# b2's term by one matmul, gb in the gatings, five expert sums by accumulating DMAs, with casting DMAs and the router on GpSimd

## The chip, the cores and the metric

One Trainium2 chip, all 8 NeuronCores. Each core runs the same program on its own 512 tokens. The metric is the device time in microseconds of the slowest core, as the median of several runs.

## The reference

```python
mod = silu(c) @ wmod                      # six vectors of 128 per batch: sa, ca, ga, sb, cb, gb
ga, gb = sign(.) * max(abs(.), 0.25)      # for both
h = layernorm(x) * (1 + ca) + sa
x = x + ga * attention(h, k, v)           # one head, 512 keys, D = 128
h = layernorm(x) * (1 + cb) + sb
logits = h @ Wr + br                      # E = 8 experts
weights = softmax over the top two logits, 0 elsewhere
out_e = gelu(h @ W1[e] + b1[e]) @ W2[e] + b2[e]     # H = 512
x = x + gb * sum_e weights[:, e] * out_e
```

All is float32. All eight experts are computed for all tokens.

## The kernel before

Each core holds 512 tokens as four tiles of 128. The attention part works on tokens in partitions; from the second normalization on, activations are transposed, with the 128 features in partitions and the 512 tokens along the free axis (GT = 512). Five engines have their own instruction lists, written out by hand in `adaln_block`, and are joined by semaphores. An engine executes its list in order, so an instruction that waits holds all that stand behind it.

**Products in two parts.** A float32 matmul is made from rounded numbers: `whi` is a weight rounded to float32r, `wlo` the rest of it, and likewise `h2hi`/`h2lo` for the input and `sphi`/`splo` for the hidden units. Each product takes three matmuls (lo*hi, hi*lo, hi*hi). `up(e)` (lines 372, 373, 376) makes the four chunks of 128 hidden units of expert e: 12 matmuls. `down(e)` (lines 407 to 409) contracts them again: 12 more of 512 columns, or 24 of 256 columns for experts 0, 1 and 7, which are done by halves.

**Who prepares what.** The weights of an expert arrive in `wraw` by one DMA of 512 KB each. `whi` is made by DVE for experts 0 and 1 (`hi_w`, line 628), by ACT for 2 to 7 (`hi_w`, line 462). `wlo` is made by POOL for experts 0 and 1 (`split_w`, line 254) and by DVE for the others (`low_w`, line 740), in two parts: part 0 for `up`, part 1 for `down`. ACT evaluates gelu on each chunk (line 504) and rounds two chunks at a time (`round_units`, line 511); DVE takes the rest (`rest_units`, line 723). For experts 0 and 1 DVE rounds as well (line 716).

**The router.** PE makes the logits (line 361); DVE adds br, takes the maxima, the differences `dlt` and the mask `keep` (lines 751 to 760); ACT takes tanh(dlt/2) as `th` (line 529); DVE makes exp from it as (1 + th) / (1 - th), the sums and the weights `wgt` (lines 772 to 790), between its rounding work for experts 0 and 1. PE transposes them (`turn_gates`, line 367), DVE copies them to `gT` (line 796), SP writes `gT` to HBM and reads it back eight times, each row broadcast to all partitions (`gbc`, line 223).

**The sum over experts.** `gate(e)` (line 729) makes (out_e + b2[e]) * weights[e] in `msk[e % 2]` (expert 0: in `acc`), and `add(e)` (line 735) adds it to `acc`, both on DVE. `gate` of expert e frees the PSUM bank that `down(e + 3)` writes. At the end `x2T + gb * acc` is made (line 839), the weights of expert 7 having been scaled by gb on ACT (line 516), then expert 7 is gated in two halves (line 843), added (line 849) and stored (line 226). gb itself is made on DVE in three steps between router steps (lines 763, 766, 770, 783).

The order of DVE at the end is

```python
gate(4); add(4); rest_units(7, 0); gate(5); rest_units(7, 1); add(5)
gate(last - 1); add(last - 1)            # last = 7
```

and PE does `up(1,1)`, half of `down(0)`, `up(2)`, the other half, `turn_gates`, `down(1)`, and then `up(e+1)`, `down(e)` for e from 2 to 6, and `down(7)`.

## Time and profile before

| | |
|---|---|
| median of 3 runs | 79.99 us (79.9 to 79.99) |
| the profiled execution's own time | 79.57 us |
| its span, slowest core (core 1) | 78.0 us |
| spans of the eight cores | 77.5 to 78.0 us |
| mean granted TensorE clock, core 1 | 0.990 of full speed |
| instructions | 1486 |

The profile shows one execution, on its slowest core. The span runs from the first to the last instruction; the profiled execution took 1.57 us more than it. The time is that of the whole launch, and the rows give starts and durations inside the span. Consecutive instructions of an engine overlap a little in the records, so that the distance between starts tells more than the duration.

### The profile page before, as it was taken

The page shows a single profiled execution, that of the slowest core. Times are in us where ns is not written, and L with a number is a line of the kernel's source. Part 1 is how long each engine was busy: PE and PEld are TensorE (multiplying, and loading weights), DVE is VectorE, ACT ScalarE, POOL GpSimd, SP SyncE. Part 2 cuts the span into 40 slices and gives each one's busy share as a digit, 9 for nine tenths or more (in the row PEclk, how much of TensorE's full clock was granted, in tenths as well). Part 3 has the DMA queues.
Part 4 walks back from the last instruction along what each step waited for, and adds up shares of the span by engine and source line. Part 5 has one row for each costly group of instructions (what it writes and reads, how often), then busy time and mean ns, then how long its engine had stood idle before and what let it go on. Part 6 is the DMA issues. An engine that isn't in the chain of part 4 may idle for free.

```text
span 78.0 us, 1486 instructions; the slowest of 8 cores (77.5 to 78.0 us)
## 1 busy us (share of the span) xinstructions
PE 65.7 (84%) x375; PEld 55.0 (70%) x375; DVE 59.6 (76%) x132; ACT 51.1 (66%) x83; POOL 9.3 (12%) x16
## 2 busy tenths in 40 slices
...
GB/s 0 209 190 224 308 305 300 359 347 311 244 21 0 4 0 0 0 0 8 4 8 59 146 309 153 275 133 0 8 0 0 0 0 4 0 0 0 0 0 135
DMA packets 3479, 7.93 MB, mean 102 GB/s; under 512 B 392, under 2 KB 904, under 8 KB 3472
## 3 DMA queue, kind: packets, MB, share of 16 engines
...
HBM read 7.57 MB, written 0.28 MB: 101 GB/s over the span
## 4 chain that ended last, share of the span: by engine, by line
PE 53%; DVE 17%; issue 11%; DMA 7%; ACT 5%; DVEq 2%; SPq 1%; POOL 1%; ACTq 0%; POOLq 0%
PE ps L372 10%; PE ps L376 9%; PE ps L373 9%; DMA k_sb<-k 7%; PE ps L407 6%; PE ps L408 6%; PE ps L409 6%; PE ps L306 4%; ACT gel L504 3%; DVE whi L628 2%; DVE acc L735 2%; DVE x_sb L656 2%; DVE splo L723 2%; PE ps L273 1%; ACT sphi L511 1%
## 5 line engine op out<-in xcount | busy, mean ns | idle before, releaser
L504 ACT ACTIVATE gel<-ps,late_sb 128x512 f32<-128x512 f32 (+1 forms) x40 | 21.3, 601 | 4.3 <-PE ps L376 2.5
L723 DVE TENSOR_TENSOR splo<-gel,sphi 128x1024 fp32r<-128x1024 f32 x16 | 19.6, 1222 | 5.1 <-ACT sphi L511 4.9
L372 PE MATMUL ps<-h2hi,wlo 128*128 128x512 f32 (+1 forms) x40 | 14.3, 364 | 1.8 <-ACT gel L504 0.9
L407 PE MATMUL ps<-sphi,wlo 128*128 128x256 f32 (+1 forms) x44 | 14.9, 338 | 0.4 <-DVE msk L729 0.4
L408 PE MATMUL ps<-splo,whi 128*128 128x256 f32 (+1 forms) x44 | 14.6, 332 | 0.0
L409 PE MATMUL ps<-sphi,whi 128*128 128x256 f32 (+1 forms) x44 | 14.6, 331 | 0.0
L511 ACT ACTIVATE sphi<-gel 128x1024 fp32r<-128x1024 f32 x12 | 12.7, 1062 | 1.9 <-PE ps L409 0.3
L373 PE MATMUL ps<-h2hi,whi 128*128 128x512 f32 (+1 forms) x40 | 13.7, 349 | 0.0
L376 PE MATMUL ps<-h2lo,whi 128*128 128x512 f32 (+1 forms) x40 | 13.1, 351 | 0.3 <-DVE h2lo L689 0.3
L372 PEld LDWEIGHTS ps<-h2hi,wlo 128*128 128x128 f32 x40 | 7.5, 188 | 3.6 <-issue 2.6
L407 PEld LDWEIGHTS ps<-sphi,wlo 128*128 128x128 f32 x44 | 8.3, 189 | 1.9 <-issue 1.0
L408 PEld LDWEIGHTS ps<-splo,whi 128*128 128x128 f32 x44 | 8.3, 189 | 0.8
L409 PEld LDWEIGHTS ps<-sphi,whi 128*128 128x128 f32 x44 | 8.3, 189 | 0.8
L373 PEld LDWEIGHTS ps<-h2hi,whi 128*128 128x128 f32 x40 | 7.5, 188 | 1.0
L376 PEld LDWEIGHTS ps<-h2lo,whi 128*128 128x128 f32 x40 | 7.1, 188 | 1.6 <-issue 0.5
L740 DVE TENSOR_TENSOR wlo<-wraw,whi 128x512 fp32r<-128x512 f32 x12 | 8.1, 680 | 0.0
L254 POOL TENSOR_TENSOR wlo<-wraw,whi 128x512 fp32r<-128x512 f32 x4 | 5.3, 1318 | 9.9 <-DVE whi L628 7.9
L462 ACT ACTIVATE whi<-wraw 128x1024 fp32r<-128x1024 f32 x6 | 6.3, 1048 | 0.0
L269 PE MATMUL ps<-ident 128*128 128x128 f32 x22 | 4.2, 364 | 1.9 <-POOL ident L234 1.9
L269 PEld LDWEIGHTS ps<-ident 128*128 128x128 f32 x22 | 4.0, 277 | 1.9 <-issue 1.9
L324 PE MATMUL ps<-vg,gel 128*128 128x128 f32 x32 | 4.2, 281 | 1.0 <-ACT gel L480 1.0
L324 PEld LDWEIGHTS ps<-vg,gel 128*128 128x128 f32 x32 | 3.8, 191 | 1.3 <-issue 1.3
...
## 6 DMA issues: line engine op xcount, KB each, us to landing
...
gbc<-gates SPq DMA_DIRECT2D x8, 256.0 KB, 6.9
...
x_sb<-x ACTq DMA_DIRECT2D x1, 256.0 KB, 3.4
k_sb<-k SPq DMA_DIRECT2D x1, 256.0 KB, 5.4
late_sb<-late SPq DMA_DIRECT2D x1, 256.0 KB, 5.7
...
```

The lines of the kernel that those rows point to most:

```text
L269: pe.matmul(to[:, 0:P], ident[:, :], ident[:, :], start=True, stop=True)
L324: mm = pe.matmul(ps_av[t][:, 0:D], pt[:, t, tile(j)], vg[:, j, :], start=(j == 0), stop=(j == KC - 1))
L372: pe.matmul(ps_u[j][:, c], wlo[:, e, tile(j)], h2hi[:, c], start=True, stop=False)
L373: pe.matmul(ps_u[j][:, c], whi[:, e, tile(j)], h2hi[:, c], start=False, stop=False)
L376: pe.matmul(ps_u[j][:, c], whi[:, e, tile(j)], h2lo[:, c], start=False, stop=True).then_inc(s["u_ready"], 1)
L407: pe.matmul(to[:, c], lo, sphi[:, e % 2, j, c], start=(j == 0), stop=False)
L408: pe.matmul(to[:, c], hi, splo[:, e % 2, j, c], start=False, stop=False)
L409: mm = pe.matmul(to[:, c], hi, sphi[:, e % 2, j, c], start=False, stop=(j == HC - 1))
L504: act.activation(gel[:, e % 2, j, c], ps_u[j][:, c], ACT.Gelu, bias=b1c[:, n:n + 1]).then_inc(s["gel_ready"], 1)
L511: act.activation(split_part(sphi, e, part), split_part(gel, e, part), ACT.Copy).then_inc(s["sp_hi_act"], 1)
L723: dve.tensor_tensor(split_part(splo, e, part), split_part(gel, e, part), split_part(sphi, e, part).bitcast(F32), ALU.subtract).then_inc(s[ ...
L740: dve.tensor_tensor(wlo[:, e, c], wraw[:, e, c], whi[:, e, c].bitcast(F32), ALU.subtract).then_inc(s["w_lo_dve"], 1)
```

## The change

- A new input `b2rows` (b2 as 8 rows of 128) is loaded by ACT's queue, 4 KB, behind x. b2.T leaves the `late` input.
- The sum of b2[e] * weights[e] is one float32 matmul of `b2r` (8 x 128) and `gT` (8 x 512) on PE, after `down(1)`. DVE's `base()` makes x2T + gb * (that) before `gate(0)`.
- `gate(e)` is now out_e * gb * weights[e]; all of the sum goes to `x2T`. For experts 0 to 4 the addition is a DMA from `msk` to `x2T` that accumulates, issued by POOL, one after another; experts 5 and 6 are added by DVE. ACT's scaling of the last weights, `acc`, and DVE's last step with gb are gone.
- `whi` of experts 3 to 7 comes by DMAs from HBM that cast to float32r, issued by POOL behind its last `split_w`. ACT's `hi_w` remains for expert 2; expert 1's is made by ACT in two parts in place of DVE.
- POOL makes gb from `mod2_copied` on (five steps) and the router's steps between `th` and `wgt`, but for the two reciprocals, which DVE makes.
- ACT loads the gelu table after the last `probs_T`, and takes tanh ahead of expert 1's last four gelus. PE does `turn_gates` ahead of the second half of `down(0)`. DVE's order around these is changed.

```diff
+    HI_BY_DMA = 3
+    ADD_BY_DMA = 5
...
+        LOW_DVE_ORDER = [(2, 0), (3, 0), (2, 1), (3, 1)] + [(e, part) for e in range(4, E) for part in range(2)]
...
     def split_w(e, part):
-        pool.wait_ge(s["w_hi_dve"], e + 1)
+        if e == 0:
+            pool.wait_ge(s["w_hi_dve"], 1)
+        else:
+            pool.wait_ge(s["w_hi_one"], part + 1)
         pool.wait_ge(w_in[e], 16)
         c = slice(part * H, (part + 1) * H)
         pool.tensor_tensor(wlo[:, e, c], wraw[:, e, c], whi[:, e, c].bitcast(F32), ALU.subtract).then_inc(s["w_lo_pool"], 1)
+
+    pool.wait_ge(s["mod2_copied"], 1)
+    pool.tensor_scalar(gsgn[:, 0:1], mod[:, GB:GB + 1], 0.0, 2.0, ALU.is_ge, ALU.mult).then_inc(s["mod2_step"], 1)
+    pool.wait_ge(s["mod2_step"], 1)
+    pool.tensor_scalar(gsgn[:, 0:1], gsgn[:, 0:1], -1.0, None, ALU.add).then_inc(s["mod2_step"], 1)
+    pool.wait_ge(s["mod2_step"], 2)
+    pool.tensor_tensor(gsgn[:, 1:2], gsgn[:, 0:1], mod[:, GB:GB + 1], ALU.mult).then_inc(s["mod2_step"], 1)
+    pool.wait_ge(s["mod2_step"], 3)
+    pool.tensor_scalar(gsgn[:, 1:2], gsgn[:, 1:2], 0.25, None, ALU.max).then_inc(s["mod2_step"], 1)
+    pool.wait_ge(s["mod2_step"], 4)
+    pool.tensor_tensor(mod[:, GB:GB + 1], gsgn[:, 0:1], gsgn[:, 1:2], ALU.mult).then_inc(s["gb_ready"], 1)
 
     split_w(0, 0)
...
+    for e in range(HI_BY_DMA, E):
+        pool.dma_start(whi[:, e, :], w[e]).then_inc(whi_in[e], 16)
+
+    pool.wait_ge(s["th_ready"], 1)
+    pool.tensor_scalar(den[:, :, :], th[:, :, :], -1.0, 1.0, ALU.mult, ALU.add).then_inc(s["den_ready"], 1)
+    pool.tensor_scalar(num[:, :, :], th[:, :, :], 1.0, None, ALU.add).then_inc(s["num_ready"], 1)
+    pool.wait_ge(s["num_ready"], 1)
+    pool.wait_ge(s["keep_ready"], 1)
+    pool.tensor_tensor(ex[:, :, :], num[:, :, :], keep[:, :, :], ALU.mult).then_inc(s["ex_ready"], 1)
+    pool.wait_ge(s["rden_ready"], 1)
+    pool.wait_ge(s["ex_ready"], 1)
+    pool.tensor_tensor(em[:, :, :], ex[:, :, :], rden[:, :, :], ALU.mult).then_inc(s["em_ready"], 1)
+    pool.wait_ge(s["em_ready"], 1)
+    pool.tensor_tensor(pair[:, :, :], em[:, :, 0:E // 2], em[:, :, E // 2:E], ALU.add).then_inc(s["esum_step"], 1)
+    pool.wait_ge(s["esum_step"], 1)
+    pool.tensor_tensor(pair[:, :, 0:2], pair[:, :, 0:2], pair[:, :, 2:4], ALU.add).then_inc(s["esum_step"], 1)
+    pool.wait_ge(s["esum_step"], 2)
+    pool.tensor_tensor(esum[:, :], pair[:, :, 0], pair[:, :, 1], ALU.add).then_inc(s["esum_ready"], 1)
+    pool.wait_ge(s["einv_ready"], 1)
+    pool.tensor_tensor(wgt[:, :, :], em[:, :, :], einv[:, :].unsqueeze(2).to_broadcast([P, TT, E]),
+                       ALU.mult).then_inc(s["wgt_ready"], 1)
+
+    pool.wait_ge(s["based"], 1)
+    for e in range(ADD_BY_DMA):
+        pool.wait_ge(s["gated"], e + 1)
+        if e > 0:
+            pool.wait_ge(s["added_dma"], 16 * e)
+        pool.dma_start(x2T[:, :], msk[:, e % NMSK, :], accum_op=ALU.add).then_inc(s["added_dma"], 16)
...
     up(2)
+    turn_gates()
     down(0, ps_o[0], half(1), part=1).then_inc(s["o_ready"], 1)
-    turn_gates()
     for h in range(2):
         mm = down(1, ps_o[1], half(h), part=h)
     mm.then_inc(s["o_ready"], 1)
+    pe.wait_ge(b2_in, 16)
+    pe.wait_ge(s["gT_ready"], 1)
+    pe.matmul(ps_x[:, :], b2r[:, :], gT[:, :], start=True, stop=True).then_inc(s["bias_ps"], 1)
...
+    act.dma_start(b2r[:, :], b2rows).then_inc(b2_in, 16)
...
     exps(3)
-    table(ACT.Gelu, 1)
+    hi_w_part(1, 0)
     probs_T(2)
     probs_T(3)
+    table(ACT.Gelu, 1)
+    hi_w_part(1, 1)
...
-    for e, h in EARLY_ORDER[1:]:
-        for j in range(HC):
-            gelu(e, j, h)
+    for j in range(HC):
+        gelu(1, j, 0)
+    for j in range(HC):
+        gelu(0, j, 1)
     act.wait_ge(s["dlt_ready"], 1)
     act.activation(th[:, :, :], dlt[:, :, :], ACT.Tanh, scale=0.5).then_inc(s["th_ready"], 1)
+    for j in range(HC):
+        gelu(1, j, 1)
     gelu(2, 0)
     gelu(2, 1)
-    hi_w(3)
...
-    hi_w(4)
...
-        if e + 2 < E:
-            hi_w(e + 2)
-        if e == E - 2:
-            scale_last_gates()
...
-    dve.tensor_copy(gsgn[:, 1:2], ps_mod2[:, GB:GB + 1]).then_inc(s["mod2_copied"], 1)
+    dve.tensor_copy(mod[:, GB:GB + 1], ps_mod2[:, GB:GB + 1]).then_inc(s["mod2_copied"], 1)
...
-    hi_w(0)
+    dve.wait_ge(w_in[0], 16)
+    dve.tensor_copy(whi[:, 0, :], wraw[:, 0, :]).then_inc(s["w_hi_dve"], 1)
     maxima(3)
-    hi_w(1)
...
     def gate(e):
         dve.wait_ge(s["o_ready"], e + 1)
         dve.wait_ge(gbc_in[e], 16)
-        dve.scalar_tensor_tensor(out=acc[:, :] if e == 0 else msk[:, e % NMSK, :], in0=ps_o[e % NO][:, :],
-                                 scalar=b2c[:, e:e + 1], in1=gbc[:, e, :],
-                                 op0=ALU.add, op1=ALU.mult).then_inc(s["gated"], 1)
+        dve.wait_ge(s["gb_ready"], 1)
+        if e == ADD_BY_DMA + 1:
+            dve.wait_ge(s["added_dma"], 16 * ADD_BY_DMA)
+        elif 2 <= e <= ADD_BY_DMA:
+            dve.wait_ge(s["added_dma"], 16 * (e - 1))
+        dve.scalar_tensor_tensor(out=msk[:, e % NMSK, :], in0=ps_o[e % NO][:, :], scalar=mod[:, GB:GB + 1],
+                                 in1=gbc[:, e, :], op0=ALU.mult, op1=ALU.mult).then_inc(s["gated"], 1)
 
     def add(e):
         dve.wait_ge(s["gated"], e + 1)
-        dve.tensor_tensor(acc[:, :], acc[:, :], msk[:, e % NMSK, :], ALU.add).then_inc(s["added"], 1)
+        if e == ADD_BY_DMA:
+            dve.wait_ge(s["added_dma"], 16 * ADD_BY_DMA)
+        else:
+            dve.wait_ge(s["added"], e - ADD_BY_DMA)
+        dve.tensor_tensor(x2T[:, :], x2T[:, :], msk[:, e % NMSK, :], ALU.add).then_inc(s["added"], 1)
+
+    def base():
+        dve.wait_ge(s["bias_ps"], 1)
+        dve.wait_ge(s["acc_ready"], 1)
+        dve.wait_ge(s["gb_ready"], 1)
+        dve.scalar_tensor_tensor(out=x2T[:, :], in0=ps_x[:, :], scalar=mod[:, GB:GB + 1], in1=x2T[:, :],
+                                 op0=ALU.mult, op1=ALU.add).then_inc(s["based"], 1)
...
     def low_w(e, part):
-        dve.wait_ge(s["w_hi_act"], e - LOW_POOL + 1)
+        if e < HI_BY_DMA:
+            dve.wait_ge(s["w_hi_act"], e - LOW_POOL + 1)
+        else:
+            dve.wait_ge(w_in[e], 16)
+            dve.wait_ge(whi_in[e], 16)
...
     rest_units(0, 0)
     round_units(1, 0)
-    rest_units(1, 0)
 
...
                       ALU.is_ge).then_inc(s["keep_ready"], 1)
-    dve.wait_ge(s["mod2_copied"], 1)
-    dve.tensor_scalar(gsgn[:, 0:1], gsgn[:, 1:2], 0.0, 2.0, ALU.is_ge, ALU.mult).then_inc(s["mod2_step"], 1)
-    round_units(0, 1)
-    dve.wait_ge(s["mod2_step"], 1)
-    dve.scalar_tensor_tensor(out=gsgn[:, 1:2], in0=gsgn[:, 0:1], scalar=-1.0, in1=gsgn[:, 1:2],
-                             op0=ALU.add, op1=ALU.mult).then_inc(s["mod2_step"], 1)
-    rest_units(0, 1)
-    dve.wait_ge(s["mod2_step"], 2)
-    dve.tensor_scalar(gsgn[:, 1:2], gsgn[:, 1:2], 0.25, None, ALU.max).then_inc(s["mod2_step"], 1)
-    dve.wait_ge(s["th_ready"], 1)
-    dve.tensor_scalar(den[:, :, :], th[:, :, :], -1.0, 1.0, ALU.mult, ALU.add).then_inc(s["den_ready"], 1)
-    dve.wait_ge(s["keep_ready"], 1)
-    dve.scalar_tensor_tensor(out=ex[:, :, :], in0=th[:, :, :], scalar=1.0, in1=keep[:, :, :],
-                             op0=ALU.add, op1=ALU.mult).then_inc(s["ex_ready"], 1)
+    rest_units(1, 0)
     dve.wait_ge(s["den_ready"], 1)
     dve.reciprocal(rden[:, :, :], den[:, :, :]).then_inc(s["rden_ready"], 1)
-    dve.wait_ge(s["ex_ready"], 1)
-    dve.wait_ge(s["rden_ready"], 1)
-    dve.tensor_tensor(em[:, :, :], ex[:, :, :], rden[:, :, :], ALU.mult).then_inc(s["em_ready"], 1)
-    round_units(1, 1)
-    dve.wait_ge(s["mod2_step"], 3)
-    dve.scalar_tensor_tensor(out=mod[:, GB:GB + 1], in0=gsgn[:, 0:1], scalar=-1.0, in1=gsgn[:, 1:2],
-                             op0=ALU.add, op1=ALU.mult).then_inc(s["mod2_ready"], 1)
-    dve.wait_ge(s["em_ready"], 1)
-    dve.tensor_reduce(esum[:, :], em[:, :, :], AX_X, ALU.add).then_inc(s["esum_ready"], 1)
+    round_units(0, 1)
+    rest_units(0, 1)
     dve.wait_ge(s["esum_ready"], 1)
     dve.reciprocal(einv[:, :], esum[:, :]).then_inc(s["einv_ready"], 1)
-    dve.wait_ge(s["einv_ready"], 1)
-    dve.tensor_tensor(wgt[:, :, :], em[:, :, :], einv[:, :].unsqueeze(2).to_broadcast([P, TT, E]),
-                      ALU.mult).then_inc(s["wgt_ready"], 1)
-
+    round_units(1, 1)
     rest_units(1, 1)
-    low_w(2, 1)
     dve.wait_ge(s["gT_ps"], 1)
     dve.tensor_copy(gT[:, :], ps_x[0:E, :]).then_inc(s["gT_ready"], 1)
+    low_w(3, 0)
     rest_units(2, 0)
-    low_w(3, 0)
+    low_w(2, 1)
     rest_units(2, 1)
     low_w(3, 1)
     low_w(4, 0)
     rest_units(3, 0)
     low_w(4, 1)
     rest_units(3, 1)
+    base()
     gate(0)
     low_w(5, 0)
     rest_units(4, 0)
-    gate(1)
     low_w(5, 1)
     rest_units(4, 1)
+    gate(1)
     low_w(6, 0)
-    add(1)
     rest_units(5, 0)
-    gate(2)
     low_w(6, 1)
     rest_units(5, 1)
-    add(2)
+    gate(2)
     low_w(7, 0)
-    gate(3)
     rest_units(6, 0)
     low_w(7, 1)
-    add(3)
+    gate(3)
     rest_units(6, 1)
     gate(4)
-    add(4)
     rest_units(7, 0)
     gate(5)
+    add(5)
     rest_units(7, 1)
-    add(5)
 
 
     last = E - 1
     gate(last - 1)
     add(last - 1)
-    dve.wait_ge(s["gbc_ready"], 1)
-    dve.wait_ge(s["added"], last - 1)
-    dve.wait_ge(s["acc_ready"], 1)
-    dve.wait_ge(s["mod2_ready"], 2)
-    dve.scalar_tensor_tensor(out=x2T[:, :], in0=acc[:, :], scalar=mod[:, GB:GB + 1], in1=x2T[:, :],
-                             op0=ALU.mult, op1=ALU.add).then_inc(s["based"], 1)
+    dve.wait_ge(gbc_in[last], 16)
     for i in range(2):
         dve.wait_ge(s["last_o"], i + 1)
         dve.scalar_tensor_tensor(out=msk[:, last % NMSK, half(i)], in0=ps_last[i][:, half(i)],
-                                 scalar=b2c[:, last:last + 1], in1=gbc[:, last, half(i)],
-                                 op0=ALU.add, op1=ALU.mult).then_inc(s["last_gated"], 1)
-    dve.wait_ge(s["based"], 1)
+                                 scalar=mod[:, GB:GB + 1], in1=gbc[:, last, half(i)],
+                                 op0=ALU.mult, op1=ALU.mult).then_inc(s["last_gated"], 1)
+    dve.wait_ge(s["added"], last - ADD_BY_DMA)
     for i in range(2):
         dve.wait_ge(s["last_gated"], i + 1)
         dve.tensor_tensor(outT[:, half(i)], x2T[:, half(i)], msk[:, last % NMSK, half(i)],
...
```

## Rows read from the trace of the kernel before

**Rows 1.** The page: busy us, share of span and instructions of each engine
```profile
...
PE 65.7 (84%) x375; PEld 55.0 (70%) x375; DVE 59.6 (76%) x132; ACT 51.1 (66%) x83; POOL 9.3 (12%) x16
...
```

**Rows 2.** Windows: one of five us in the expert stage: busy (and instructions), clock, DMA share, GB/s
```profile
...
55.00:60.00 5.00, 5.00 (x24) 4.05 (x23) 4.15 (x6) 4.71 (x7) 0.00 (x0) 1.00 0.01 3
...
```

**Rows 3.** Timeline of PE, 32 to 73 us: start, duration, instruction, idle before it
```profile
...
35.72 0.28 PE L407 MATMUL ps<-sphi,wlo 128*128 128x256 f32 x1
...
37.17 0.60 PE L367 MATMUL ps<-ident,wgt 128*8 128x128 f32 x4
...
41.34 0.47 PE L372 MATMUL ps<-h2hi,wlo 128*128 128x512 f32 x1 [0.71 <-DVE wlo L740]
...
69.74 0.36 PE L407 MATMUL ps<-sphi,wlo 128*128 128x256 f32 x1 [0.38 <-DVE msk L729]
...
72.62 0.28 PE L409 MATMUL ps<-sphi,whi 128*128 128x256 f32 x1
```

**Rows 4.** Timeline of DVE, the tail, same columns
```profile
...
69.86 1.23 DVE L723 TENSOR_TENSOR splo<-gel,sphi 128x1024 fp32r<-128x1024 f32 x1 [0.48 <-ACT sphi L511]
71.00 0.69 DVE L735 TENSOR_TENSOR acc<-acc,msk 128x512 f32<-128x512 f32 x1
71.61 0.74 DVE L729 SCALAR_TENSOR_TENSOR msk<-ps,late_sb,gbc 128x512 f32<-128x512 f32 x1
...
73.39 0.75 DVE L839 SCALAR_TENSOR_TENSOR x2T<-acc,mod,x2T 128x512 f32<-128x512 f32 x1 [0.24 <-DVE acc L735]
...
74.84 0.75 DVE L849 TENSOR_TENSOR outT<-x2T,msk 128x256 f32<-128x256 f32 x2
```

**Rows 5.** Timelines of DVE, POOL and ACT, 14 to 21 us
```profile
...
14.40 0.69 DVE L628 CAST whi<-wraw 128x1024 fp32r<-128x1024 f32 x1
...
15.61 1.50 DVE L628 CAST whi<-wraw 128x1024 fp32r<-128x1024 f32 x1
...
20.26 0.60 DVE L675 TENSOR_SCALAR xh<-x_sb,mv,rstd 128x128 f32<-128x128 f32 x2 [0.84 <-POOL rstd L244]
...
15.29 1.27 POOL L254 TENSOR_TENSOR wlo<-wraw,whi 128x512 fp32r<-128x512 f32 x1 [7.10 <-DVE whi L628]
...
19.46 0.69 POOL L244 TENSOR_TENSOR rstd<-veps,mhalf 128x2 f32<-128x2 f32 x1 [0.89 <-DVE veps L670]
...
16.58 1.28 ACT L452 ACT_TABLE_LOAD   x1
...
```

**Rows 6.** Groups by form: busy us, mean ns of one, idle before
```profile
...
L723 DVE TENSOR_TENSOR splo<-gel,sphi 128x1024 fp32r<-128x1024 f32 x16 | 19.6, 1222 | 5.1 <-ACT sphi L511 4.9
L504 ACT ACTIVATE gel<-ps,late_sb 128x512 f32<-128x512 f32 x24 | 15.1, 677 | 2.1 <-DVE splo L723 1.9 <-PE ps L376 0.2
L511 ACT ACTIVATE sphi<-gel 128x1024 fp32r<-128x1024 f32 x12 | 12.7, 1062 | 1.9 <-PE ps L409 0.3
...
L740 DVE TENSOR_TENSOR wlo<-wraw,whi 128x512 fp32r<-128x512 f32 x12 | 8.1, 680 | 0.0
...
L462 ACT ACTIVATE whi<-wraw 128x1024 fp32r<-128x1024 f32 x6 | 6.3, 1048 | 0.0
...
L306 PE MATMUL ps<-kT,ht 128*128 128x512 f32 x8 | 4.2, 612 | 0.3 <-DVE kT L611 0.3
...
```

**Rows 7.** Timeline of DVE: the router's first step
```profile
...
31.72 0.18 DVE L751 TENSOR_TENSOR lg<-ps,late_sb 128x32 f32<-128x32 f32 x1
```

**Rows 8.** GB/s in 40 slices; DMA issues (KB, us to landing); SP's waits; SP's time to issue wraw (ns, min/median/max)
```profile
...
GB/s 0 209 190 224 308 305 300 359 347 311 244 21 0 4 0 0 0 0 8 4 8 59 146 309 153 275 133 0 8 0 0 0 0 4 0 0 0 0 0 135
...
gbc<-gates SPq DMA_DIRECT2D x8, 256.0 KB, 6.9
...
x_sb<-x ACTq DMA_DIRECT2D x1, 256.0 KB, 3.4
...
SPq L221 <- DMA gates<-gT: 1.2, 1, 1.2
...
L217 SPq DMA_DIRECT2D wraw<-w x8: 429/664/782, 3.4 to 8.2; - x8
...
```

More of the change, by code:

```diff
@@ L18, with adaln_block @@
 FILL_START, FILL_NORM = 9, 2
-def adaln_block(nc, first, x, wm_first, k, late, w, gates, out):
+def adaln_block(nc, first, x, wm_first, k, late, b2rows, w, gates, out):
     _, TT, D = x.shape
@@ L42, in adaln_block @@
     B1_COL = V_COL + KC * D
-    B2_COL = B1_COL + E * HC
-    WR_COL = B2_COL + E
+    WR_COL = B1_COL + E * HC
     BR_COL = WR_COL + E
@@ L111, in adaln_block @@
         rden = sb("rden", [P, TT, E])
+        num = sb("num", [P, TT, E])
+        pair = sb("pair", [P, TT, E // 2])
         ex = sb("ex", [P, TT, E])
@@ L117, in adaln_block @@
         gT = sb("gT", [E, GT])
+        b2r = sb("b2r", [E, D])
         gbc = sb("gbc", [P, E, GT])
@@ L158, in adaln_block @@
         first_in, x_in, wm_first_in, k_in = map(sem, ("first_in", "x_in", "wm_first_in", "k_in"))
-        wm_in, late_in = map(sem, ("wm_in", "late_in"))
+        wm_in, late_in, b2_in = map(sem, ("wm_in", "late_in", "b2_in"))
         w_in = [sem(f"w_in{e}") for e in range(E)]
+        whi_in = {e: sem(f"whi_in{e}") for e in range(HI_BY_DMA, E)}
         gbc_in = [sem(f"gbc_in{e}") for e in range(E)]
         gates_out = sem("gates_out")
-        names = """zeroed ident_ready cexp c1 crec sil_ready mod_ps mod_ready mod2_copied mod2_step mod2_ready
+        names = """zeroed ident_ready cexp c1 crec sil_ready mod_ps mod_ready mod2_copied mod2_step gb_ready mod2_ready
             ga_ps ga_step ga_ready k_stat k_aggr k_var k_rstd xkh_ready kfac_ps kfac_ready kraw_ps kraw_ready kcols_ps kT_ready
@@ L200, in wait_low @@
             else:
-                eng.wait_ge(s["w_lo_dve"], 2 * (e - LOW_POOL) + part + 1)
+                eng.wait_ge(s["w_lo_dve"], LOW_DVE_ORDER.index((e, part)) + 1)
         def split_part(t, e, part):
```

21 lines of the change are left out of this document (8 added, 13 removed).

## The prediction, made before the change was run

> **What bounds the kernel now.** I read the page first, for the engines' shares [rows 1]: PE is the busiest, 65.7 us of 78.0, but DVE and ACT have 59.6 and 51.1. The windows of the expert stage say who is full [rows 2]: from 55 to 60 us PE is busy throughout and ACT for 4.71 of 5 us, DVE for 4.15, POOL not at all. The timeline of PE puts the stage in order [rows 3]. `up(3)` starts at 41.34 after a wait for `wlo` of 0.71 us; from there `up(3)` to `up(7)` and `down(2)` to `down(6)`, 120 matmuls of 512 columns, run with no gap to 69.2, 27.9 us or 0.232 each, at full clock. `down(7)` is 24 matmuls of 256 columns: it starts at 69.74, 0.38 us late, and its last ends at 72.9, so 0.12 us each and some 0.1 of waiting. Then the timeline of DVE tells what ends the span [rows 4]: its last rest is done at 71.0, and add(5), gate(6), add(6), the step with gb (73.39) and two half gates follow, so that the output steps start at 74.84, 1.9 us after PE was done. So three things bound the end: how early `up(3)` starts (U below), 30.8 us of matmuls (27.9 + 2.9), and DVE's tail. From 74.84 to the end of the span are 3.16 us of additions and stores that the change leaves alone.
>
> **Expert 1's rounding leaves DVE.** DVE casts expert 0's weights in 0.69 us at 14.40, but expert 1's in 1.50 at 15.61 [rows 5]. The second overlaps POOL's `split_w` of 15.29 to 16.56: it got on only when POOL was done. This is what the Trainium skill's page "SBUF — State Buffer" says under "Who interferes with whom": DVE and GpSimd share one port pair, and the one that comes first holds it for its whole instruction. Now ACT makes the two halves. The first, half of 1.05 us [rows 6], stands where the table load of 1.28 us stood (16.58) and ends at 17.15; POOL's `split_w(1,0)` (1.27) ends at 18.45, and `root`, then 0.69, at 19.2 in place of 20.15. DVE has done its statistics by then, since its 1.4 us cast is gone. The table load now lies between 18.3 and 19.8, where ACT had nothing; the second half ends just as `input2_T` is wanted. DVE's normalization starts at 19.25, not 20.26: **1.0 us earlier**, and POOL, PE and ACT follow it up to `up(2)`. POOL's five steps for gb are of the smallest kind and lie before 15.29, where POOL was idle. The 4 KB of b2 are wanted 25 us after they are asked for: nothing.
>
> **The router on POOL.** By that shift `up(2)` ends at 34.7 instead of 35.72 [rows 3], and the next on PE is now `turn_gates`, which waits for `wgt`. DVE's `rest_units(1,0)` moves behind the router's head, so tanh comes at 30.5 to 30.75 (the head began at 31.72 [rows 7]; 1.0 and a rest of 1.14 earlier it can begin at 29.6). From there I place the steps with the port held. DVE's rests read two operands from SBUF and take 1.22 us [rows 6]; `rest_units(1,0)` holds the port until 31.75, so that `den` comes at 31.95; the reciprocal and the cast run to 33.0, `rest_units(0,1)` to 34.3, and in the gaps POOL gets one or two of its steps done. The rest of them, at 0.2 each, as DVE's step of that size takes 0.18 [rows 7], give the sums at 35.1, the reciprocal at 35.3, and `wgt` behind the next cast at **36.1**. PE has waited 1.4 us. Behind it stand turn_gates (0.36), 12 halves of `down(0)` (1.44), 24 of `down(1)` (2.88), and b2's matmul: a float32 one of 512 columns takes two records of 0.51 to 0.52 from start to start in the scores (eight records of `L306` for four products [rows 6]), 1.03. Sum: **U = 41.8**, 0.5 later than now. The old gap of 0.71 goes, since `low_w(3,0)` stands before `rest_units(2,0)`. If the port costs nothing, `wgt` is there by 34.7 and U = 40.5. If `wgt` also misses the gap ahead of `rest_units(1,1)`, it comes at 37.3 and U = 43.0. Between the ends I take the held port, since the 1.50 us row shows it.
>
> **The casting DMAs.** They take 5 x 1.05 us from ACT [rows 6], which was busy for 4.71 of 5 us [rows 2] and now has a fifth of each expert's 5.57 us free. It no longer runs level with PE: that removes the 0.5 us that `down(7)` lost to gate(5), which stood behind a rest that waited for ACT [rows 3]. But POOL must have issued all five before it begins on the router: it is free of `split_w` at 25.1 and wanted at 30.8, 1.14 us each. SP takes 0.43 to 0.78 us to issue one of the same size [rows 8]; POOL's price is not shown. With 1.0 each they are hidden; I take that. Their 2.6 MB have from 26 to 37 us for the first of them, in an idle stretch. Where the issue takes longer, each us past 1.14, times five, moves U. The five sums, had they all stayed on DVE, would have cost it 3 us, but DVE had idle time there; what counts is the tail.
>
> **The tail and the accumulating DMAs.** Behind the last rest now come gate(6) (0.84 from start to start [rows 4]), add(6) (0.6) and the two half gates (0.42 each): 2.3 us, before 3.84. If nothing else holds them, the outputs start at the later of PE's end plus 0.5 and this: the rest at U + 29.15, so U + 31.45, and the span is U + 34.6. But add(5) stands in front of that rest and waits for all five DMAs. They are serial, and the last two decide. gate(3) stands behind `rest_units(6,0)`. `up(6)`'s second chunk ends at U + 18.2; gelu (0.65) and rounding (1.05) [rows 6] bring U + 20.0; rest (1.15), `low_w(7,1)` (0.6) and the gate (0.7) end at **U + 22.5**. gate(4) is done at U + 24.4, so with a latency L over 1.9 us its DMA starts when the previous one lands and lands itself at U + 22.5 + 2L. DVE could do add(5) from U + 27.4, and 0.1 to 0.2 us late costs nothing, so **L = 2.5 us is free**, and every 0.1 above costs 0.2. Past that: add 0.6, rest 1.15, 2.3: outputs at U + 26.55 + 2L, span U + 29.7 + 2L.
> No row has an accumulating DMA. Below stands 2.05: gates' 16 KB take 1.2 us [rows 8], and 256 KB at the 309 GB/s reached while `gbc` is read [rows 8] 0.85. Above stands 6.9, that of `gbc`, eight in a queue, and nearer 3.4, that of x's 256 KB. Two streams must be read, which gives 1.2 + 1.7 = **2.9**, and I take it. Span: 41.8 + 29.7 + 5.8 = **77.3, 0.7 less than 78.0**.
> The Trainium skill ("DMA: Bandwidth & Descriptors", "Anatomy of one DMA — SWDGE (gpsimd) path") fits such a transfer as 2.0 us plus its bytes over 436 GB/s; by this estimate L would be 2.6 and the saving 1.3 us.
>
> **The sum.** The profiled execution took 79.57 us, 1.57 over its span; less 0.7 that is 78.9. The median of the runs is 0.42 above that execution: **79.3**.
>
> **The rivals.**
> *A. The DMAs are cheap or the port is free.* With L of 2.6 or less the end is PE's and DVE's own: U + 34.6 to 34.9, 76.4 to 76.7, 78.4 to 78.7 as a median; with U = 40.5 and L = 2.9, 76.0, or 78.0. For it: POOL is idle [rows 2], and small steps slip between rests. Against it: the 1.50 us cast.
> *B. Slower: add(5) waits.* The point from which it decides is 29.7 + 2L + 41.8 = 78.0, L = 3.25. x's 256 KB already took 3.4 [rows 8], with one stream only, and POOL's issue comes on top. L = 4.2 gives 79.9, or **81.9**. PE then stands still before the second half of `down(7)`.
> *C. Slower: POOL's queue is late.* With 1.8 us for each casting DMA POOL is free at 34.1, `den` comes 2.3 us late and so does U: 79.6, or 81.6. All of the expert stage moves.
> *D. It moves nothing,* the 1.0 us won at the start being eaten by PE's wait and the tail by add(5): L near 3.2.
>
> **Chances.** Forecast (faster by 0.3 to 1.2) 0.33, A 0.20, B 0.30, C 0.10, D 0.07. 0.2%, or 0.16 us, is about what a measurement of this kernel can tell from no change. So faster 0.53, same 0.07, slower 0.40. The range goes from 77.8 (U = 40.5, L = 2.8) to 82.0 (B with L = 4.2, C). The forecast's own is 78.7 to 79.7.
>
> **What would show it.** Right: DVE's normalization at 19.3; PE idle for some 1.4 us before turn_gates, with POOL's `wgt` as the releaser; `up(3)` at 41.8; one accumulating DMA in 2.9 us from gate to semaphore; a wait of DVE before add(5) of up to 1 us, and outputs at 74.1. ACT's share falls by 5 us, POOL's rises. Wrong: a wait for `whi` before a `low_w`; `den` far behind `th`, with POOL still issuing (C); add(5) waiting over 2 us (B); no wait there at all (A); or a lower granted clock of PE after its new wait.

## The result and the profile after

The changed kernel takes **84.78 us** (the kernel before 79.94 beside it), 6.1% more: ratio 1.0608, 95% interval 1.0583 to 1.0633. Some executions of any kernel here have one or more cores that run some per cent longer: the medians count them, the ratios and intervals leave them out. The forecast was 79.3. The profiled execution took 84.71 us, its span is 83.1 us on core 5; the span of before was 78.0.

The page of the changed kernel first, the row that answers to [rows 1]:

```profile
...
PE 69.8 (84%) x377; PEld 57.2 (69%) x377; DVE 55.6 (67%) x118; ACT 47.8 (58%) x79; POOL 21.8 (26%) x39
...
```

DVE and ACT have less to do than before, by 4.0 and 3.3 us; POOL has 12.5 more. That is what the change was to bring, and the span is 5.1 us longer. The busy shares say nothing of why.

The timeline of POOL in the expert stage (start, duration, instruction, idle before it and what ended it):

```profile
...
51.70 0.94 POOL L310 DMA_DIRECT2D x2T<-msk  x1 [15.32 <-DVE msk L780]
...
62.92 0.86 POOL L310 DMA_DIRECT2D x2T<-msk  x1 [5.36 <-DVE msk L780]
66.75 0.86 POOL L310 DMA_DIRECT2D x2T<-msk  x1 [2.98 <-DMA x2T<-msk]
71.11 0.86 POOL L310 DMA_DIRECT2D x2T<-msk  x1 [3.49 <-DMA x2T<-msk]
```

The last two accumulating DMAs are issued 3.8 and 4.4 us after the ones ahead of them. POOL is idle for 3.0 and 3.5 us before them: it waits until the previous sum has landed. (Before the fourth it would have waited nearly as long for gate(3), which is done at 66.1, just as the third lands; before the fifth it waits for the landing alone.) What stands behind, in the timeline of DVE, which answers to [rows 4]:

```profile
...
65.41 0.75 DVE L780 SCALAR_TENSOR_TENSOR msk<-ps,mod,gbc 128x512 f32<-128x512 f32 x1
...
70.70 0.75 DVE L780 SCALAR_TENSOR_TENSOR msk<-ps,mod,gbc 128x512 f32<-128x512 f32 x1
74.53 0.69 DVE L789 TENSOR_TENSOR x2T<-x2T,msk 128x512 f32<-128x512 f32 x1 [3.08 <-DMA x2T<-msk]
75.14 1.22 DVE L769 TENSOR_TENSOR splo<-gel,sphi 128x1024 fp32r<-128x1024 f32 x1
...
79.50 0.48 DVE L876 SCALAR_TENSOR_TENSOR msk<-ps,mod,gbc 128x256 f32<-128x256 f32 x1 [0.80 <-PE ps L456]
79.90 0.75 DVE L882 TENSOR_TENSOR outT<-x2T,msk 128x256 f32<-128x256 f32 x2
```

gate(3) is done at 66.1. add(5) would have been possible from 71.4 and starts at 74.53, when the fifth DMA has landed. The rest of expert 7 stands behind it, to 76.3, though ACT had rounded its input at 71.8. PE waits for that rest (timeline of PE, answering to [rows 3]):

```profile
...
36.53 0.60 PE L414 MATMUL ps<-ident,wgt 128*8 128x128 f32 x4 [1.50 <-POOL wgt L302]
...
41.33 1.12 PE L482 MATMUL ps<-gT,b2r 8*128 8x512 f32 x2
42.38 0.50 PE L419 MATMUL ps<-h2hi,wlo 128*128 128x512 f32 x1
...
51.47 0.47 PE L454 MATMUL ps<-sphi,wlo 128*128 128x512 f32 x1 [0.42 <-DVE msk L780]
...
71.81 0.36 PE L454 MATMUL ps<-sphi,wlo 128*128 128x256 f32 x1 [0.49 <-DVE msk L780]
...
76.50 0.55 PE L454 MATMUL ps<-sphi,wlo 128*128 128x256 f32 x1 [3.07 <-DVE splo L769]
...
77.27 0.41 PE L454 MATMUL ps<-sphi,wlo 128*128 128x256 f32 x1
...
```

Four places are to be seen. Before `turn_gates` PE is idle for 1.50 us, for `wgt` of POOL; b2's matmul takes the 1.05 us from 41.33 on, and `up(3)` starts at 42.38, 1.0 us later than before. At 51.47 PE waits 0.42 us for gate(0). At 76.50 it has stood for 3.07 us, and the twelve matmuls that follow are 0.21 us apart and not 0.12. The windows of the last 8 us say why, here on core 5 (busy time and instructions of PE, its weight loads, DVE, ACT, POOL; granted clock; DMA share; GB/s):

```profile
...
75.00:80.00 5.00, 2.90 (x12) 2.63 (x12) 3.69 (x7) 0.00 (x0) 0.00 (x0) 0.66 0.00 0
...
```

The same windows on core 7:

```profile
...
75.00:80.00 5.00, 1.62 (x12) 1.45 (x12) 4.16 (x8) 0.00 (x0) 0.00 (x0) 1.00 0.02 6
...
```

On core 5 the granted clock was 0.66 of full speed in that stretch: from 76 to 78 us it was 0.50, the lower of the two levels of 2.4 and 1.2 GHz. The other cores but one had 0.64 to 0.74. On core 7 it stayed at 1.00 after the same wait (3.09 us), and core 7 has the shortest span, 81.8 us.

The start of the expert part is read from DVE, against [rows 5]:

```profile
...
14.35 0.68 DVE L690 CAST whi<-wraw 128x1024 fp32r<-128x1024 f32 x1
...
19.49 0.60 DVE L721 TENSOR_SCALAR xh<-x_sb,mv,rstd 128x128 f32<-128x128 f32 x2 [0.90 <-POOL rstd L249]
...
```

From the cast of expert 0's weights to the second normalization there are 5.14 us, where there were 5.86 (14.40 to 20.26): the start gained 0.7 us.

### The profile page after: what moved, and what is told of

The parts are those of the page before. It is cut to its first block, busy times and chain, and to the rows that moved or that the text cites. A ratio compares the mean times of both kernels' runs of the same rounds, so it can differ in the third digit from the quotient of the medians.

```text
span 83.1 us, 1526 instructions; the slowest of 8 cores (81.8 to 83.1 us)
## 1 busy us (share of the span) xinstructions
PE 69.8 (84%) x377; PEld 57.2 (69%) x377; DVE 55.6 (67%) x118; ACT 47.8 (58%) x79; POOL 21.8 (26%) x39
## 4 chain that ended last, share of the span: by engine, by line
PE 40%; issue 15%; DVE 13%; DMA 13%; ACT 7%; POOL 6%; DVEq 2%; POOLq 0%; ACTq 0%
DMA x2T<-msk 13%; PE ps L316 5%; PE ps L353 5%; PE ps L454 5%; PE ps L456 4%; PE ps L455 4%; ACT gel L562 4%; PE ps L320 3%; PE ps L419 3%; PE ps L423 3%; ACT sphi L569 3%; PE ps L420 2%; PE ps L371 2%; DVE splo L769 2%; DVE msk L780 2%
## 5 line engine op out<-in xcount | busy, mean ns | idle before, releaser
L562 ACT ACTIVATE gel<-ps,late_sb 128x512 f32<-128x512 f32 (+1 forms) x40 | 21.9, 600 | 8.7 <-PE ps L423 7.4
L454 PE MATMUL ps<-sphi,wlo 128*128 128x256 f32 (+1 forms) x44 | 15.5, 353 | 4.0 <-DVE splo L769 3.1
L455 PE MATMUL ps<-splo,whi 128*128 128x256 f32 (+1 forms) x44 | 15.2, 344 | 0.0
L456 PE MATMUL ps<-sphi,whi 128*128 128x256 f32 (+1 forms) x44 | 15.2, 344 | 0.0
L454 PEld LDWEIGHTS ps<-sphi,wlo 128*128 128x128 f32 x44 | 8.8, 200 | 6.0 <-issue 5.1
L310 POOL DMA_DIRECT2D x2T<-msk x5 | 4.4, 877 | 31.2 <-DVE msk L780 24.7
L456 PEld LDWEIGHTS ps<-sphi,whi 128*128 128x128 f32 x44 | 8.8, 201 | 0.9
L455 PEld LDWEIGHTS ps<-splo,whi 128*128 128x128 f32 x44 | 8.9, 202 | 0.8
L316 PE MATMUL ps<-ident 128*128 128x128 f32 x22 | 4.8, 400 | 1.9 <-POOL ident L239 1.9
L780 DVE SCALAR_TENSOR_TENSOR msk<-ps,mod,gbc 128x512 f32<-128x512 f32 x7 | 5.2, 744 | 0.0
```

Source lines behind the costliest of these rows:

```text
L316: pe.matmul(to[:, 0:P], ident[:, :], ident[:, :], start=True, stop=True)
L454: pe.matmul(to[:, c], lo, sphi[:, e % 2, j, c], start=(j == 0), stop=False)
L455: pe.matmul(to[:, c], hi, splo[:, e % 2, j, c], start=False, stop=False)
L456: mm = pe.matmul(to[:, c], hi, sphi[:, e % 2, j, c], start=False, stop=(j == HC - 1))
L562: act.activation(gel[:, e % 2, j, c], ps_u[j][:, c], ACT.Gelu, bias=b1c[:, n:n + 1]).then_inc(s["gel_ready"], 1)
L780: dve.scalar_tensor_tensor(out=msk[:, e % NMSK, :], in0=ps_o[e % NO][:, :], scalar=mod[:, GB:GB + 1], in1=gbc[:, e, :], op0=ALU.mult, op1= ...
```

## The experiments

The theory after the result: the chain of five accumulating DMAs is slower than I had it, add(5) waits for it, and the work for expert 7 stands behind add(5); PE's clock falls on top. The rivals: the router on GpSimd and b2's matmul, which make the stage start late, or a slower stage throughout.

**e1: all sums on DVE.**

```diff
-    ADD_BY_DMA = 5
+    ADD_BY_DMA = 0
...
                 rest_units(6, 1)
+                add(3)
                 gate(4)
+                add(4)
                 rest_units(7, 0)
```

(and add(0) to add(2) each behind the next `low_w`.)

> The changed kernel with all seven expert sums on DVE and no accumulating DMA; everything else of the change stays. Theory (the serial DMAs hold add(5), and with it the rest and PE behind it): the 3.1 us wait of DVE and of PE at the end goes, PE keeps its full clock to the end, and the outputs start about 31.5 us after up(3) starts (42.4), so a span near 77.2 and a time near 79.0. Rival (the router on GpSimd and b2's matmul, which make up(3) 1.0 us later, and a slower expert stage are the cause): the time stays above 82.

80.7 us, ratio 1.0118 (1.0067 to 1.0169). 4.1 us of the 4.8 are gone, so the accumulating DMAs, with what stands behind them, are the cause of most of the loss. But the forecast of 79.0 was 1.7 us too low: what is left of the change is still slower than the kernel before, so that the late start of the stage, the first rival, has its part (e5 and e10 give its size). The timeline of DVE on core 2 shows where:

```profile
...
69.70 1.23 DVE L769 TENSOR_TENSOR splo<-gel,sphi 128x1024 fp32r<-128x1024 f32 x1
...
71.77 0.69 DVE L787 TENSOR_TENSOR x2T<-x2T,msk 128x512 f32<-128x512 f32 x1 [0.17 <-DVE msk L778]
72.38 1.22 DVE L769 TENSOR_TENSOR splo<-gel,sphi 128x1024 fp32r<-128x1024 f32 x1
...
75.90 0.75 DVE L885 TENSOR_TENSOR outT<-x2T,msk 128x256 f32<-128x256 f32 x2
```

DVE works with no pause here; add(5) stands ahead of the last rest again and PE still waits 0.48 us for gate(5). Outputs at 75.9, where the forecast had 73.9.

**e2: add(5) behind the last rest.** The DMAs stay.

```diff
                 gate(5)
-                add(5)
                 rest_units(7, 1)
+                add(5)
```

> The changed kernel with add(5) placed behind rest_units(7, 1); the DMAs are as they were. Theory (it is what stands behind the waiting add that costs): the rest of expert 7 is made at 71.9 as soon as ACT has rounded, PE goes on at 73.2 with no stop of 3 us, at full clock; add(5) still waits until 74.5, then gate(6), add(6) and the last gates follow, outputs at 77.6, span 80.8, time 82.4. Rival (the DMAs' landing alone sets the end): no more than 0.5 us gained, 84.3.

82.22 us, ratio 1.0318 (1.0281 to 1.0355); span 80.5. The forecast was 82.4 and 80.8. DVE on core 4:

```profile
...
71.96 1.22 DVE L769 TENSOR_TENSOR splo<-gel,sphi 128x1024 fp32r<-128x1024 f32 x1 [0.47 <-ACT sphi L569]
74.48 0.69 DVE L789 TENSOR_TENSOR x2T<-x2T,msk 128x512 f32<-128x512 f32 x1 [1.29 <-DMA x2T<-msk]
...
77.40 0.75 DVE L882 TENSOR_TENSOR outT<-x2T,msk 128x256 f32<-128x256 f32 x2
```

The DMA lands when it did, at 74.5, and add(5) waits 1.29 us. Only its place in DVE's list has changed, and 2.6 us are gone: more than half of the loss was in what stood behind the wait. From add(5) to the outputs there are 2.9 us in place of 5.4. The rest, 1.1 us from start to start, is no longer among them, and PE, which now stands for 0.1 us only, makes its last twelve matmuls 0.12 us apart, which is worth the other 1.3.

**e3: PE is kept busy in its wait.**

```diff
+                fill(12, ps_u[0])
                 for i in range(2):
                     down(E - 1, ps_last[i], half(i), range(HB, HC)).then_inc(s["last_o"], 1)
```

> The changed kernel with 12 matmuls of the identity into a free PSUM bank ahead of the last 12 matmuls, so that PE works while it waits for add(5). Theory (PE's granted clock falls because it stood still for 3 us): the last 12 matmuls take 0.12 us each and not 0.21, the granted clock is 1.00 to the end on every core, and the time falls by about 1.2 us to 83.5. Rival (the clock falls for another reason): 0.21 us each again and 84.8.

PE on core 1:

```profile
...
73.49 2.84 PE L316 MATMUL ps<-ident 128*128 128x128 f32 x24
76.56 0.36 PE L454 MATMUL ps<-sphi,wlo 128*128 128x256 f32 x1 [0.23 <-DVE splo L770]
...
76.99 0.28 PE L454 MATMUL ps<-sphi,wlo 128*128 128x256 f32 x1
...
```

The twelve fills are done in 2.84 us, the wait is 0.23, and the granted clock is 1.00 from 75 to 80 us on all eight cores; from the first L454 to the next are 0.43 us, where it was 0.77 in the changed kernel (76.50 to 77.27). The span of the slowest core is 81.7, 1.4 us less. So the fall of the clock came from PE's standing still. But the time is 84.54 us (ratio 1.0619, 1.0552 to 1.0686): no gain. In all four executions of e3 the time is 2.45 to 2.7 us over the longest span; elsewhere here it is 1.5 to 1.6, but for e9, where five of six have 1.8 to 1.9. I did not find what those 1.0 us outside of the span are. So e3 shows what the low clock costs inside the span only. In e2, where PE does not stand still either, the time fell by as much as the span.

**e4: plain copies in place of the accumulating ones.** Left out: the sums of experts 0 to 4 and b2's term. **e11: accumulating DMAs of half the columns.** Left out: the other half of these sums.

```diff
-                    pool.dma_start(x2T[:, :], msk[:, e % NMSK, :], accum_op=ALU.add)
+                    pool.dma_start(x2T[:, :], msk[:, e % NMSK, :])                            # e4
+                    pool.dma_start(x2T[:, 0:HALF], msk[:, e % NMSK, 0:HALF], accum_op=ALU.add)  # e11
```

> The changed kernel with its five DMAs from msk to x2T as plain copies of the same size on the same queue; the sums of experts 0 to 4 and b2's term are thereby left out. Theory (reading the destination and adding costs about a third of a DMA's 3.8 us from issue to issue): 2.6 to 3.0 us from issue to the next issue, add(5) waits 2 us less, and the time falls by some 2.5 us or more. Rival (the price is the fixed one of a DMA issued by GpSimd, whatever it does): 3.8 us again, and no change in time.

> The changed kernel with accumulating DMAs of 256 of the 512 columns (128 KB); the other half of the sums of experts 0 to 4 is left out. Theory (most of a DMA's price is fixed): 0.86 us to issue again, landing 2.8 us after the issue starts where 256 KB take 3.4, and 3.4 us from issue to issue; time about 83.4. Rival (it goes by bytes): landing in 1.9 us, 2.5 from issue to issue, and add(5) hardly waits.

The DMA issues of e4 (KB, median us to landing):

```profile
...
x2T<-msk POOLq DMA_DIRECT2D x5, 256.0 KB, 2.4
...
```

The same view of e11:

```profile
...
x2T<-msk POOLq DMA_DIRECT2D x5, 128.0 KB, 2.8
...
```

POOL's last two issues in e4, in its timeline:

```profile
...
68.34 0.54 POOL L310 DMA_DIRECT2D x2T<-msk  x1 [3.31 <-DVE msk L780]
71.35 0.54 POOL L310 DMA_DIRECT2D x2T<-msk  x1 [2.47 <-DMA x2T<-msk]
```

And the last in e11:

```profile
...
70.31 0.86 POOL L310 DMA_DIRECT2D x2T<-msk  x1 [2.86 <-DMA x2T<-msk]
```

Of the changed kernel's own DMAs the tile view says 3.3, 3.4 and 3.9 us from the start of the issue to the landing (least, median, most). A plain copy of the same 256 KB takes 2.4 us and 3.0 from issue to issue, an accumulating one of 128 KB 2.8 and 3.7. So the addition costs 1.0 us to landing, 0.3 of it in POOL's time to issue (0.86 against 0.54), and halving the bytes saves 0.6: by an estimate from these two sizes, 2.2 of the 3.4 us do not go by bytes. DVE's wait before add(5) falls from 3.08 to 0.75 us in e4 and to 1.82 in e11. The single times are 82.47 and 82.21 us. e4's holds one core that is behind the others from its first load on (80.9 us beside 79.1 on the median one), so it says less than its rows. e11's is 1.2 us less than expected. The clock is the reason: after the shorter wait of PE (1.82 us) it was 1.00 from 74 to 79 us on seven of the eight cores. Only on core 3, the slowest, it fell, to a mean of 0.71. I had counted on the low clock in all of them.

**e5: `turn_gates` back behind the second half of `down(0)`.** The DMAs stay.

```diff
                 up(2)
-                turn_gates()
                 down(0, ps_o[0], half(1), part=1).then_inc(s["o_ready"], 1)
+                turn_gates()
```

> The changed kernel with turn_gates back behind the second half of down(0); the accumulating DMAs stay. Theory (the 1.5 us for which PE waits for wgt are due to the place of turn_gates, since 12 matmuls, 1.44 us, could be done in that time): up(3) starts at 40.9 in place of 42.4, everything behind it, the DMAs too, comes 1.4 us earlier, time 83.3. Rival (wgt is only the first of several late steps; the copy of gT and the rests behind it are late too): up(3) gains less than 0.5 us, time 84.3 or more.

83.35 us, ratio 1.0450 (1.0405 to 1.0495), span 81.5. On core 3 `turn_gates` runs at 36.55 with no wait, `up(3)` starts at 40.96 and add(5) at 73.14, both 1.4 us earlier, as expected. PE had lost 1.4 us for nothing but the order of two of its steps.

**e6: the two together.** All sums on DVE, `turn_gates` back, and

```diff
                 low_w(4, 0)
+                base()
                 rest_units(3, 0)
...
                 gate(4)
+                gate(5)
                 rest_units(7, 0)
-                gate(5)
+                add(4)
                 add(5)
                 rest_units(7, 1)
```

**e7** is e6 with ADD_BY_DMA = 3, **e8** is e6 with HI_BY_DMA = 8 and `hi_w(3)` to `hi_w(7)` on ACT at the places of the kernel before.

> All sums on DVE, turn_gates back, base() made before rest_units(3, 0), gate(5) ahead of rest_units(7, 0), add(4) and add(5) between the two rests of expert 7. Theory: up(3) at 40.9, no wait of 0.4 us of PE for gate(0) nor of 0.5 for gate(5), outputs at 73.4, span 76.6, time 78.4: faster than the kernel before by 1.5 us or more. Rival (casting DMAs and the router on GpSimd slow the expert stage in a way not seen so far): no better than the kernel before, 79.6 or more.

> The same as e6, but the sums of experts 0, 1 and 2 by accumulating DMAs. Theory (such a DMA takes 4 us from gate to landing and costs nothing while a whole expert of 5.6 us lies before the next wait): the last one is issued some 61 us in and has landed at 65, when DVE asks for it; within 0.3 us of e6. Rival (the DMAs themselves slow DVE, or GpSimd's issue does): 0.5 us or more slower than e6.

> The same as e6, but whi of experts 3 to 7 made by ACT as in the kernel before, with no casting DMA. Theory (ACT's five casts of 1.05 us made it run level with PE, so that gelu and the rounding of expert 7 came late): 0.5 to 1.0 us slower than e6, about 79.2. Rival (the casts on ACT were hidden): the same as e6 within 0.2 us.

| | median us | ratio to before | 95% interval |
|---|---|---|---|
| e6 | 78.50 | 0.9844 | 0.9810 to 0.9878 |
| e7 | 78.39 | 0.9848 | 0.9808 to 0.9888 |
| e8 | 78.31 | 0.9826 | 0.9794 to 0.9858 |

All three beat both kernels, e6 the kernel before by 1.6%. e6's time is the one expected (78.4), though its gain is 1.2 us and not the 1.5 expected, as the kernel before took 79.67 beside it. How the gain over e1 divides between the order of DVE's steps and `turn_gates` is known only for the second, by e5. The timeline of DVE in e6, on core 6:

```profile
...
68.90 1.48 DVE L789 TENSOR_TENSOR x2T<-x2T,msk 128x512 f32<-128x512 f32 x2
70.30 1.22 DVE L769 TENSOR_TENSOR splo<-gel,sphi 128x1024 fp32r<-128x1024 f32 x1
...
73.82 0.75 DVE L887 TENSOR_TENSOR outT<-x2T,msk 128x256 f32<-128x256 f32 x2
```

And that of PE on the same core:

```profile
...
40.20 1.12 PE L482 MATMUL ps<-gT,b2r 8*128 8x512 f32 x2
41.25 0.50 PE L419 MATMUL ps<-h2hi,wlo 128*128 128x512 f32 x1
...
```

PE has no wait left for gate(0) or gate(5) there. e7 is the same as e6 within the intervals: three accumulating DMAs, some 5.6 us apart, are neither a gain nor a loss. e8 is the same too, and its PE does not wait for gate(5) either: my theory of the casts, that ACT's five of them had made expert 7 late, is refuted for this order of DVE's steps. They were hidden on ACT, and taking 5 us from it brought nothing.

**e9: the router back on DVE; e10: no matmul of b2** (its term is left out, and `base()` is a plain copy of `x2T` onto itself). Both start from e6.

```diff
                 rest_units(0, 1)
-                dve.wait_ge(s["esum_ready"], 1)
+                ...                              # e9: den, ex, rden, em, esum, einv, wgt, as before the change
...
-                pe.matmul(ps_x[:, :], b2r[:, :], gT[:, :], start=True, stop=True).then_inc(s["bias_ps"], 1)   # e10
```

> e6 (all sums on DVE, turn_gates back, reordered) with the router's steps between th and wgt back on DVE, behind rest_units(0, 1). Theory (beside DVE's rests GpSimd's steps take 0.6 to 0.8 us each where they take 0.2 on DVE, so the move gained nothing): wgt is there 0.5 to 1.2 us earlier, but is hidden behind down(0) since turn_gates went back; within 0.3 us of e6. Rival (GpSimd's router relieved DVE, which has the rests to do): 0.5 us or more slower than e6.

> e6 without b2's matmul; base() copies x2T onto itself, so b2's term is left out of the result. Theory (PE is full from there on, so the matmul costs its 1.05 us): up(3) starts 1.05 us earlier and the time falls by 0.9 to 1.1 us to 77.5. Rival (DVE's and ACT's steps for expert 7 set the end): under 0.4 us.

e9 is inconclusive by its time: 0.9895, 0.9818 to 0.9972, an interval that holds e6's. In the trace seven of its eight cores have spans of 75.8 to 76.5 us, e6's 76.1 to 76.8, so nothing is lost without GpSimd. DVE's steps in e9, in its timeline on core 0:

```profile
...
34.00 0.18 DVE L811 TENSOR_SCALAR den<-th 128x32 f32<-128x32 f32 x1
...
35.62 0.19 DVE L825 TENSOR_TENSOR wgt<-em,einv 128x32 f32<-128x32 f32 x1
...
```

And GpSimd's in the changed kernel:

```profile
...
31.08 0.83 POOL L287 TENSOR_SCALAR den<-th 128x32 f32<-128x32 f32 x1 [2.65 <-ACT th L583]
...
32.40 0.61 POOL L291 TENSOR_TENSOR ex<-num,keep 128x32 f32<-128x32 f32 x1 [0.21 <-DVE rden L828]
33.52 0.82 POOL L294 TENSOR_TENSOR em<-ex,rden 128x32 f32<-128x32 f32 x1 [0.51 <-POOL ex L291]
34.49 0.22 POOL L296 TENSOR_TENSOR pair<-em 128x16 f32<-128x16 f32 x1
...
35.82 0.57 POOL L302 TENSOR_TENSOR wgt<-em,einv 128x32 f32<-128x32 f32 x1 [0.42 <-DVE einv L832]
```

Beside them DVE had, in the changed kernel, `rest_units(1, 0)` and `rest_units(0, 1)`:

```profile
...
30.61 1.22 DVE L769 TENSOR_TENSOR splo<-gel,sphi 128x1024 fp32r<-128x1024 f32 x1
...
33.01 1.23 DVE L769 TENSOR_TENSOR splo<-gel,sphi 128x1024 fp32r<-128x1024 f32 x1
```

On DVE all seven steps take from 34.00 to 35.8, with none of the work for expert 1 in between, and `rest_units(0, 1)` ahead of them. On GpSimd they go from 31.08 to 36.4, and wait for DVE's reciprocals and for its larger instructions. `den` takes 0.83 us and ends at 31.91, 0.1 behind the first rest (31.83). `em` takes 0.82 and ends at 34.34, 0.1 behind the second (34.24). `ex` (0.61) and `wgt` (0.57) end 0.1 behind a cast of DVE each. `num`, also of 32 columns, begins at 31.88, when the first rest is over, and takes 0.31. `pair`, of 16 columns, took 0.22 with no DVE instruction beside it.

e10 takes 77.15 us, 0.9673 (0.9648 to 0.9697): 1.35 us less than e6, more than the matmul's 1.05 and the 1.1 expected. PE starts `up(3)` at 40.15 in place of 41.25, and the outputs start at 72.61 in place of 73.82, 1.2 us earlier; the last 0.1 is not explained. The shorter `base()` (0.41 us) is not on the path, as DVE waits for ACT behind it. So in this stage b2's matmul costs all that it takes, and DVE's `gate` did the same work for nothing when it added b2 on the way: it took 0.74 us with b2 [rows 4] and takes 0.75 without.

**e12: one part alone.** The kernel before, with expert 1's `whi` made by ACT in two halves and the gelu table loaded behind the last `probs_T`; nothing else.

```diff
                 exps(3)
-                table(ACT.Gelu, 1)
+                hi_w_part(1, 0)
                 probs_T(2)
                 probs_T(3)
+                table(ACT.Gelu, 1)
+                hi_w_part(1, 1)
...
                 maxima(3)
-                hi_w(1)
```

> The kernel before with one part of the change alone: whi of expert 1 made by ACT in two halves, the gelu table loaded behind the last probs_T. Theory (DVE's cast of 1.5 us lay on the path): DVE's second normalization starts 0.8 us earlier and all behind it, time 78.9. Rival (the 0.8 us are lost again ahead of the expert stage, where PE waits for wlo and ACT runs level with PE): under 0.3 us gained.

79.46 us beside 79.85, 0.9942 (0.9914 to 0.9970): a gain of some 0.5 us, between the two expectations. The timeline of DVE on core 2:

```profile
...
14.93 0.69 DVE L638 CAST whi<-wraw 128x1024 fp32r<-128x1024 f32 x1
...
20.04 0.60 DVE L684 TENSOR_SCALAR xh<-x_sb,mv,rstd 128x128 f32<-128x128 f32 x2 [0.88 <-POOL rstd L244]
...
```

And that of PE:

```profile
...
27.23 0.36 PE L375 MATMUL ps<-h2hi,wlo 128*128 128x256 f32 x1 [0.84 <-ACT gel L514]
...
41.45 0.47 PE L375 MATMUL ps<-h2hi,wlo 128*128 128x512 f32 x1 [0.71 <-DVE wlo L749]
...
```

From the cast of expert 0's weights to the normalization are 5.11 us; it was 5.86 before, so this part brings the whole gain of the start, some 0.75 us. 0.3 of it is lost at 27.23, where PE waits 0.84 us for gelu (0.52 before), and `up(3)` still waits 0.71 us for `wlo`. What is left, 0.4 to 0.5 us, is what the time shows.

## Why the prediction was wrong, by its own steps

**The end result** was on the other side. Rival B, given 0.30, is what happened, and worse than I had it (81.9). The point from which it was to decide (L = 3.25 at U = 41.8) was right in kind, and B's example of L = 4.2 is the value measured; I had no row for it, so that the agreement is luck. B was 2.9 us too low because it had all the other terms as the forecast had them, and the range ended at 82.0 for the same reason. From the forecast span of 77.3 to 83.1 there are 5.8 us, which the list below divides. The first item needs two lines of SP's timeline in the kernel before, the DMA of 16 KB and the one behind it:

```profile
...
39.44 0.34 SPq L220 DMA_DIRECT2D gates<-gT  x1
41.03 4.20 SPq L223 DMA_DIRECT2D gbc<-gates  x8
```

- **"1.2 + 1.7 = 2.9, and I take it": the step that failed.** L runs from the end of gate(3), 66.1, over two DMAs to 74.5: 4.2 us each. Each consists of 0.6 us until POOL issues (behind the gate, or behind the landing of the DMA ahead) and of 3.8 or 3.3 us from there to the landing. That is 2 x 1.3 = 2.6 us more than forecast. The 0.6 stood at nothing in the sum, although rival B had said that POOL's issue comes on top. And the fixed part of 1.2 us was mis-sized: these were SP's wait alone. From the start of the issue to the next one there are 1.6, since SP takes 0.34 to issue. With 0.85 us for 256 KB that makes 2.4 or 2.5, which is what the plain copy of e4 takes. The second stream was reckoned nearly right, 0.85 us where the addition costs 1.0. The nearest row, x's 3.4, would have been right for the landing, but not for the 0.6 us ahead of each issue. The Trainium skill's fit ("DMA: Bandwidth & Descriptors", "Anatomy of one DMA — SWDGE (gpsimd) path"), which gave 2.6, does not hold for the accumulating DMA: the trace has 3.4. For the plain copy of e4, with 2.4, the trace agrees within 0.2.
- **"Past 29.7 + 2L": the 1.3 us behind add(5).** From add(5) to the outputs I had 4.05 us; the trace has 5.37, since PE's last twelve matmuls ran 0.21 us apart. I named a lower clock as something that would show the prediction wrong and gave it no price. e3 shows that it comes from PE's wait; in e2, where PE stands for 0.1 us only, the last twelve are 0.12 us apart again.
- **U = 41.8 was 42.4: 0.6 us.** The order of events was right: `den` done at 31.9, `wgt` at 36.4 (forecast 36.1), PE's wait 1.5 us (1.4), the matmul 1.05 (1.03). The start gave 0.7 us and not 1.0, which is half of the 0.6; the rest is in small hand-overs from engine to engine. That GpSimd's steps would be held by DVE's rests was right too: `den` and `em` end 0.1 us behind them.
- **gate(3) at U + 22.5 was U + 23.7: 1.2 us.** 0.6 of it is PE's wait for gate(0) (0.82 us from start to start, where 0.23 are usual), which now has `base()` ahead of it; I had not gone through that wait at all. 0.5 lies between the end of `up(6)`'s second chunk (61.35) and the rest that uses it (63.66): 2.3 us, where I had reckoned 1.8 for gelu and rounding, with nothing for the hand-overs between PE, ACT and DVE.
- **"Casting DMAs": hidden, as said,** and rival C is refuted: POOL issued all five in 3.1 us, 0.54 to 0.8 each, and was idle for 2.65 before `den`. The gain that I ascribed to them was none (e8, in e6's order). gate(5) was late by its place behind `rest_units(7, 0)`, not by ACT: PE waits for it neither in e6 nor in e8.
- **b2's matmul** was priced in U and rightly; what I did not say is that nothing stood against it (e10).

The sum of the terms: 0.6 + 1.2 + 2.6 + 1.3 = 5.7 of 5.8 us.

What stays open: the 1.0 us outside of the span in e3, and 0.3 in e9; and why one core of eight kept its clock after the same wait. It is not a matter of the core: in two other executions of the changed kernel it was cores 0 and 1, and cores 3 and 7, whose mean clock was 0.999 or 1.000 and whose spans were the shortest.
